# Attention probabilities in two f16 halves, turned by DMA, with the normalisation behind the product

**Profile.** How to read it: one execution, slowest core, us unless ns; L and a number is a source line. 1 busy time by engine, 2 the same in 40 slices (tenths; PEclk the granted TensorE clock), 3 DMA queues, 4 the chain that set the end, 5 groups by cost and what they waited for, 6 DMA issues and landing times.

```text
span 187.5 us, 5971 instructions; the slowest of 8 cores (186.1 to 187.5 us)
## 1 busy us (share of the span) xinstructions
PE 175.0 (93%) x2162; PEld 136.7 (73%) x2162; DVE 146.9 (78%) x500; ACT 123.9 (66%) x380; POOL 105.1 (56%) x155
## 2 busy tenths in 40 slices
...
DMA packets 7372, 13.23 MB, mean 71 GB/s; under 512 B 944, under 2 KB 5808, under 8 KB 7344
## 3 DMA queue, kind: packets, MB, share of 16 engines
...
## 4 chain that ended last, share of the span: by engine, by line
PE 81%; DVE 7%; issue 3%; DMA 3%; ACT 2%; POOL 1%; SPq 1%; POOLq 0%; DVEq 0%; ACTq 0%
PE psum L465 56%; PE psum L569 6%; PE psum L622 5%; PE psum L558 4%; PE psum L636 3%; DMA input_or_hT<-xT_dram 3%; PE psum L473 3%; DVE scores_or_probsT L966 3%; PE psum L611 3%; ACT input_or_hT L741 1%; DVE sidesT_lo L828 1%; DVE z L946 1%; POOL actT_lo L1081 1%; PE psum L544 1%; DVE bn L952 1%
## 5 line engine op out<-in xcount | busy, mean ns | idle before, releaser
L761 ACT ACTIVATE probs<-scores_or_probsT,minus_max 128x128 f32<-128x128 f32 x96 | 37.2, 391 | 5.6 <-DVE minus_max L966 5.5
L465 PE MATMUL psum<-actT_hi,w_sides_hi 128*128 128x256 f16 (+1 forms) x147 | 39.5, 271 | 1.2 <-POOL actT_lo L1081 1.2
L465 PE MATMUL psum<-actT_hi,w_sides_lo 128*128 128x256 f16 (+1 forms) x147 | 39.5, 270 | 0.0
L465 PE MATMUL psum<-actT_lo,w_sides_hi 128*128 128x256 f16 (+1 forms) x147 | 39.5, 270 | 0.0
L1143 POOL TENSOR_TENSOR probs<-probs,prob_scale 128x512 f32<-128x512 f32 x24 | 24.8, 1051 | 8.7 <-DVE prob_scale L999 8.5
L966 DVE CUSTOM_DVE_ANT_0 scores_or_probsT<-psum,edge_bias 128x128 f32<-128x128 f32 x96 | 21.4, 285 | 2.7 <-PE psum L611 2.4
L680 ACT ACTIVATE sidesT_hi<-psum 128x512 f16<-128x512 f32 x24 | 14.1, 591 | 14.1 <-PE psum L465 14.0
L828 DVE TENSOR_TENSOR sidesT_lo<-psum,sidesT_hi 128x512 f16<-128x512 f32 x24 | 16.1, 681 | 7.3 <-ACT sidesT_hi L680 7.3
L465 PE MATMUL psum<-x1T_hi,w_sides_hi 128*128 128x256 f16 x72 | 19.6, 273 | 0.0
L465 PE MATMUL psum<-x1T_lo,w_sides_hi 128*128 128x256 f16 x72 | 19.6, 273 | 0.0
L465 PE MATMUL psum<-x1T_hi,w_sides_lo 128*128 128x256 f16 x72 | 19.6, 273 | 0.0
...
## 6 DMA issues: line engine op xcount, KB each, us to landing
...
input_or_hT<-xT_dram SPq DMA_DIRECT2D x8, 192.0 KB, 4.6
x_nat<-x_dram SPq DMA_DIRECT2D x8, 192.0 KB, 3.8
...
probs<-weights_dram SPq DMA_DIRECT2D x4, 192.0 KB, 5.2
out_dram<-x SPq DMA_DIRECT2D x4, 192.0 KB, 2.2
```

What stands on the lines that cost most here:

```text
L465: last = pe.matmul(to, lhs(lh, t), rhs(rh, t), start=(t == 0 and k == 0), stop=(t == HC - 1 and k == 2))
L761: last = act.activation(probs[s][:, h, :], scores_or_probsT[s][:, h, :], ACT.Exp, bias=minus_max[s][:, h:h + 1], scale=-1.0, accum_out=row ...
```

**Starting point.**

| what | kernel before |
|---|---|
| runs, us | 189.96, 212.04, 212.78 |
| the profiled execution's span, us | 187.5 (cores 186.1 to 187.5) |
| granted TensorE clock, by core | 0.992 to 0.999 |
| TensorE busy, us (share) | 175.0 (93%) |
| VectorE | 146.9 (78%) |
| ScalarE | 123.9 (66%) |
| GpSimd | 105.1 (56%) |
| chain that ended last | PE 81%, DVE 7%, DMA 3% |

**Computes.**

```python
x = _layernorm(x + _L0_gnn_ref(x, adj, ...), axis=-1)   # x (64, 128, 384), adj (64, 128, 128)
x = _layernorm(x + _L1_gnn_ref(x, adj, Wq, Wk, Wv, bv, Wo, bo), axis=-1)
# _L0: two layers of masked graph attention, each
u = u_left * adj_tri + u_left * diag_mask + u_right * swapaxes(adj_tri)   # u_side = h (h W_side^T)^T / temper
attention = exp(u) * adj / (sum(exp(u) * adj) + 1e-10)
h = relu(layer_norm(attention @ (h @ W_lin.T + b_lin)))
# _L1: twelve heads of width 32
q, k, v = x @ Wq.T, x @ Wk.T, x @ Wv.T + bv
a = einsum('bnhd,bmhd->bhnm', q, k) * SCALE + adj
a = where(all(a == 0, axis=-1), -inf, a)
a = nan_to_num(softmax(a, axis=-1))                    # 12 x 128 x 128 for one graph
o = einsum('bhnm,bmhd->bnhd', a, v).reshape(B, N, 384)
return o @ Wo.T + bo
```

**Modification.** The exponentials are no longer scaled. ScalarE copies each third of them (four heads) to f16 and GpSimd subtracts, which gives a low half; both halves replace the scores in SBUF. SyncE then issues one transposing DMA for each third, SBUF to SBUF. The values are split in the same way, and the product with them takes three f16 terms, 36 matmuls for a graph in the place of 12 f32 ones. The factor of each row and head is spread over the 32 columns of the head, transposed by TensorE (three blocks), copied out of PSUM by ScalarE and multiplied into the product by VectorE. The low half of that product moves from VectorE to GpSimd. The whole TIMETABLE is in a new order, the loading of the weights too. The core of the diff:

```diff
+            def turn(n, k):
+
+                s = n % SETS
+                sp.wait_ge(p_lo_ready.sem, p_lo_ready.at(n, f"p_lo{k}"))
+                sp.dma_start_transpose(
+                    third_halves(probs_or_probsT[s], k).rearrange("p (t n) -> p t n", n=P),
+                    third_halves(scores_or_halves[s], k)).then_inc(turned[s], 16)
...
+            def inverse_T(n):
+
+                pe.wait_ge(own.sem, own.at(n, "prob_scale"))
+                transpose_rows(n, "invT", v_or_o[n % SETS])
...
-            def p_T(n, k):
-
-                pe.wait_ge(probs_scaled.sem, probs_scaled.at(n, f"p_scale{k}"))
-                bank_free(n, f"pT{k}")
-                for j in range(HB):
-                    last = pe.transpose(bank(n, f"pT{k}", j * P, (j + 1) * P), probs[n % SETS][:, k * HB + j, :],
-                                        ident[:, :])
+            def o_product(n):
+
+                s = n % SETS
+
+                pe.wait_ge(v_hi_ready.sem, v_hi_ready.at(n, "v_hi"))
+                pe.wait_ge(v_lo_ready.sem, v_lo_ready.at(n, "v_lo"))
+                bank_free(n, "oT")
+                pe.wait_ge(turned[s], turns(n))
+                to = bank(n, "oT")
+                for c in range(HC):
+                    probsT = third_halves(probs_or_probsT[s], c).rearrange("p (t g n) -> p t g n", t=2, g=GROUPS)
+                    for term, (v_half, p_half) in enumerate(((HI, HI), (HI, LO), (LO, HI))):
+                        for g in range(GROUPS):
+                            h = c * GROUPS + g
+                            last = pe.matmul(to[g * D:(g + 1) * D, c * P:(c + 1) * P],
+                                             v_halves[s][:, v_half, h * D:(h + 1) * D], probsT[:, p_half, g, :],
+                                             start=(term == 0), stop=(term == TERMS - 1))
                 last.then_inc(filled.sem, 1)
 
-            def o_product(n):
-
-                s = n % SETS
-
-                pe.wait_ge(act_took.sem, act_took.at(n, f"pT{THIRDS - 1}"))
-                pe.wait_ge(dve_took.sem, dve_took.at(n, "v"))
-                bank_free(n, "oT")
-                to = bank(n, "oT")
-                for h in range(HEADS):
-                    c, g = divmod(h, GROUPS)
-                    last = pe.matmul(to[g * D:(g + 1) * D, c * P:(c + 1) * P], v[s][:, h * D:(h + 1) * D],
-                                     scores_or_probsT[s][:, h, :], start=True, stop=True)
-                last.then_inc(filled.sem, 1)
...
-            def p_copy(n, k):
-
+            def p_hi(n, k):
+
+                s = n % SETS
                 act.wait_ge(min_ready.sem, min_ready.at(n, "min"))
-                copied(n, f"pT{k}", flat(scores_or_probsT[n % SETS][:, third_heads(k), :]), bank(n, f"pT{k}"))
+                act.wait_ge(probs_ready.sem, probs_ready.at(n, f"probs{k}"))
+                act.activation(third_halves(scores_or_halves[s], k)[:, 0:HB * P],
+                               flat(probs_or_probsT[s][:, third_heads(k), :]), ACT.Copy).then_inc(p_hi_ready.sem, 1)
...
                 dve.wait_ge(own.sem, own.latest((n, "live"), (n, "inverse")))
-                dve.scalar_tensor_tensor(out=prob_scale[s][:, :], in0=live[s][:, :],
-                                         scalar=1.0 / W_SCALE, in1=inverse_sum[s][:, :],
+                dve.wait_ge(v_lo_ready.sem, v_lo_ready.at(n, "v_lo"))
+                live_, inverse_ = (t[s][:, :].unsqueeze(2).to_broadcast([P, HEADS, D]) for t in (live, inverse_sum))
+                dve.scalar_tensor_tensor(out=v_or_o[s][:, :].rearrange("p (h d) -> p h d", d=D), in0=live_,
+                                         scalar=1.0 / W_SCALE, in1=inverse_,
                                          op0=ALU.mult, op1=ALU.mult).then_inc(own.sem, 1)
+
+            def o_scale(n):
+
+                o = v_or_o[n % SETS][:, :]
+                dve.wait_ge(act_took.sem, act_took.at(n, "invT"))
+                dve.wait_ge(filled.sem, filled.at(n, "oT"))
+                dve.tensor_tensor(o, bank(n, "oT", 0, H), o, ALU.mult).then_inc(dve_took.sem, 1)
...
-            def p_scale(n, k):
-
-                s = n % SETS
-
-                pool.wait_ge(own.sem, own.at(n, "prob_scale"))
-                pool.tensor_tensor(probs[s][:, third_heads(k), :], probs[s][:, third_heads(k), :],
-                                   prob_scale[s][:, third_heads(k)].unsqueeze(2).to_broadcast([P, HB, P]), ALU.mult)\
-                    .then_inc(probs_scaled.sem, 1)
+            def p_lo(n, k):
+
+                s = n % SETS
+
+                pool.wait_ge(p_hi_ready.sem, p_hi_ready.at(n, f"p_hi{k}"))
+                halves = third_halves(scores_or_halves[s], k)
+                pool.tensor_tensor(halves[:, HB * P:], probs_or_probsT[s][:, third_heads(k), :].rearrange("p h n -> p (h n)"),
+                                   halves[:, 0:HB * P], ALU.subtract).then_inc(p_lo_ready.sem, 1)
```

More of the change, by code:

```diff
@@ L45 @@
[L45 to L49, removed]
@@ L55 @@
[L55 to L59, removed]
@@ L65 @@
[L65 to L94, removed]
@@ L95 @@
-4:p_copy0 4:pT2 4:p_copy1 1:root_out 0:y 3:p_copy2 4:p_copy2 6:scores1 6:probs0 6:scores2 0:add 6:min 7:direct 4:oT 3:oT
-5:p_scale0 7:scores0 7:scores1 6:live 6:probs1 6:v 7:v 3:o_hi 3:o_lo 6:probs2 4:o_hi 5:p_scale1 6:inverse 7:probs0
-6:v_bias 6:prob_scale 3:y 5:p_scale2 5:residual 6:p_scale0 6:p_scale1 5:pT0 7:probs1 7:scores2 5:v 0:bn_out 6:pT0 5:pT1
-3:add 0:aggr_out 7:probs2 4:o_lo 7:min 7:inverse 6:p_copy0 0:var_out 7:live 2:bn_out 5:p_copy0 6:pT1 6:p_scale2 5:pT2
-7:prob_scale 0:root_out 6:pT2 5:v_bias 7:p_scale0 3:bn_out 6:p_copy1 7:v_bias 4:y 6:p_copy2 7:pT0 2:aggr_out 3:aggr_out
@@ new lines @@
+0:load_w3 0:load_w2 0:load_w4 0:w_lo1 0:w_lo0 0:x_hi 1:lin0 0:first_x_lo 0:w_hi3 3:x_hi 0:w_hi2 0:m0_0 0:w_lo3 0:m_hi0_0
+0:lin0 0:load_adj 0:w_lo2 3:load_adj 0:m_lo0_0 2:load_xT 0:u_first0 0:m0_1 3:x_lo 0:load_lin0_rows 0:w_hi4 2:x_hi
+1:u_first0 0:w_lo4 0:m_hi0_1 1:load_adj 0:lin_bias0 2:x_lo 0:m_lo0_1 0:m0_2 0:load_w10 1:masks 1:lin_bias0 0:m_hi0_2
+2:m0_0 0:m_lo0_2 2:m_hi0_0 0:u0 1:u0 0:masks 2:load_adj 0:mask0 0:side0 1:mask0 0:load_w9 0:exp0 1:side0 0:att0 1:exp0
+2:m_lo0_0 2:m0_1 1:att0 0:load_w7 0:ctx0 0:bn_ctx0 0:w_hi9 0:eps0 0:w_hi7 0:load_rows 1:ctx0 0:aggr_ctx0 2:m_hi0_1
@@ new lines @@
+0:root_ctx0 1:bn_ctx0 0:spread0 2:m0_2 3:lin0 0:scale0 0:load_w6 1:aggr_ctx0 0:shift_ctx0 2:masks 1:eps0 0:load_w11
+2:m_lo0_1 1:root_ctx0 1:spread0 0:norm0 1:scale0 1:shift_ctx0 0:zT 2:m_hi0_2 2:m_lo0_2 2:u_first0 1:norm0 1:zT
+3:u_first0 0:load_w8 0:relu 3:lin_bias0 0:load_w14 0:w_lo9 3:masks 2:u0 3:u0 0:h_hi 3:mask0 0:w_hi6 0:h_lo 3:side0
+1:relu 2:lin0 2:mask0 2:lin_bias0 0:lin1 2:side0 2:exp0 0:w_lo6 2:att0 0:load_x 2:ctx0 3:exp0 3:att0 3:ctx0 1:h_hi
+0:w_lo7 1:h_lo 0:load_w13 2:bn_ctx0 2:load_x 2:aggr_ctx0 3:bn_ctx0 0:edge_bias 0:m1_0 2:eps0 2:root_ctx0 3:aggr_ctx0
@@ new lines @@
+2:spread0 2:scale0 3:root_ctx0 1:edge_bias 0:w_hi8 3:eps0 0:w_hi10 3:spread0 2:shift_ctx0 0:m1_1 0:w_lo8 2:norm0
+0:m_hi1_0 0:load_w12 3:scale0 0:u_first1 3:shift_ctx0 2:zT 0:m1_2 0:lin_bias1 3:norm0 2:relu 5:load_xT 0:m_hi1_1
+0:m_lo1_0 2:h_hi 0:m_hi1_2 3:zT 0:m_lo1_1 1:lin1 1:u_first1 0:m_lo1_2 3:relu 3:h_hi 0:w_hi14 2:h_lo 3:h_lo 3:edge_bias
+1:u1 2:edge_bias 1:mask1 0:u1 0:w_hi12 1:side1 2:lin1 2:m1_0 7:load_xT 0:w_lo14 1:exp1 0:mask1 4:load_xT 0:side1 1:att1
+0:exp1 1:lin_bias1 1:load_x 2:m_hi1_0 5:load_adj 0:w_hi13 2:lin_bias1 0:att1 0:w_lo12 1:ctx1 0:ctx1 2:m1_1 1:bn_ctx1
@@ new lines @@
+2:m1_2 1:eps1 2:u_first1 1:aggr_ctx1 3:lin1 0:bn_ctx1 4:x_hi 0:aggr_ctx1 1:root_ctx1 0:eps1 1:spread1 0:root_ctx1 4:x_lo
+2:m_lo1_0 6:load_xT 0:spread1 0:scale1 1:scale1 2:m_hi1_1 1:shift_ctx1 2:m_lo1_1 0:shift_ctx1 3:u_first1 5:x_hi 1:norm1
+1:gain 0:w_lo10 2:m_hi1_2 2:m_lo1_2 1:sum 2:u1 4:load_adj 5:x_lo 3:lin_bias1 1:bn_sum 3:u1 0:norm1 0:gain 3:mask1 4:m0_0
+4:m_hi0_0 2:mask1 2:side1 0:w_hi11 3:side1 0:sum 1:aggr_sum 1:var_sum 4:m_lo0_0 0:bn_sum 6:x_hi 3:load_x 4:m0_1 3:exp1
+4:u_first0 0:aggr_sum 0:w_lo11 2:exp1 1:root_sum 0:var_sum 5:masks 1:x1 7:x_hi 3:att1 4:masks 7:load_adj 2:att1
@@ new lines @@
+4:m_hi0_1 4:m0_2 5:u_first0 0:root_sum 6:load_adj 6:x_lo 4:m_lo0_1 1:xT 3:ctx1 2:ctx1 5:load_x 4:m_hi0_2 1:xT_hi
+4:m_lo0_2 0:x1 1:xT_lo 3:bn_ctx1 4:u0 5:u0 2:bn_ctx1 0:xT 2:aggr_ctx1 4:lin0 3:aggr_ctx1 5:mask0 7:x_lo 5:side0 4:mask0
+4:side0 2:root_ctx1 2:eps1 3:root_ctx1 0:xT_hi 2:spread1 5:exp0 3:eps1 4:exp0 2:scale1 3:spread1 5:lin0 2:shift_ctx1
+4:lin_bias0 5:lin_bias0 2:norm1 3:scale1 5:att0 6:masks 0:xT_lo 6:m0_0 3:shift_ctx1 4:att0 0:w_lo13 4:ctx0 2:gain
+3:norm1 0:qk0 2:sum 4:bn_ctx0 2:bn_sum 2:aggr_sum 4:load_x 5:ctx0 4:aggr_ctx0 6:m0_1 3:gain 4:root_ctx0 4:eps0 6:m_hi0_0
@@ new lines @@
+7:masks 6:m_lo0_0 5:bn_ctx0 5:aggr_ctx0 6:m0_2 6:m_hi0_1 3:sum 0:qk_hi0 0:qk1 5:eps0 5:root_ctx0 4:spread0 0:qk2
+3:bn_sum 4:scale0 7:u_first0 5:spread0 4:shift_ctx0 3:aggr_sum 6:m_hi0_2 3:var_sum 6:m_lo0_1 4:norm0 4:zT 5:scale0
```

(74 more changed lines are left out.)

76 lines of the change are left out of this document (37 added, 39 removed).

**Effect.** Run time went up by 6.7%.

The changed kernel is slower: its runs stand to those of the kernel before as 1.0673, with a 95% interval of 1.0571 to 1.0776. In microseconds, 202.19 and 203.07 stand against 189.96. The profiled execution spans 200.5 us, against 187.5 before.

What follows compares the result with a forecast made beforehand. TensorE sets the late pace, with VectorE right behind capping the gain. From 189.96 us, about 3.5 of TensorE's 10.5 us saving survive and 2 us are given back: 188.5 us, range 183.5 to 205 us.

Steps and rivals of the forecast that it cites:

- VectorE stood close behind TensorE and would cap the gain: From 140 to 180 us, VectorE, busy 18.71 and 18.93 us of each 20, keeps TensorE's saving from all reaching the end.
- the size of VectorE's added work: VectorE's row factors grow from 12 to 384 columns: some 0.4 us more for a graph, 3 us in all.
- 4 or 5 us of room on VectorE: VectorE's idle 1 to 1.5 us in each 20 lets the late stretches shrink by 4 or 5 us at most.
- 3.5 us were entered: Of the 10.5 us off TensorE, about 3.5 us survive VectorE and the new order.
- GpSimd's new work: 24 passes stay near 1051 ns, 16 more over 384 columns add about 12 us, well inside GpSimd's idle time.
- TensorE's sum: TensorE loses 12.9 us of probability transposes and 6.3 of f32 product, gains 5.5 and 3.2: 10.5 us less.
- the new product: On TensorE, 288 short f16 matmuls, priced like the 288 of the score product: 5.5 us.
- the transposes of the factor: On TensorE, 24 transposes of the inverse sums, a quarter of 12.9 us: 3.2 us more.
- The 2 us given back for the longer end: A graph's longer last chain, with a DMA of about 5.2 us and little TensorE work to fill the wait, costs 2 us.
- The slower side: Slower by over 2%, chance 0.34; its strongest way was slow transposing DMAs, ending the kernel near 204 us.
- a queue of transposing DMAs: Transposing DMAs run one after the other, far below the rate of plain ones, so the kernel ends near 204 us.
- 96 us of DMAs in 70 us: 24 transposing DMAs at 4 us each take 96 us, more than the some 70 us in which they can run.

**Why the prediction was wrong.**

The main cause of the measured outcome: the change took the pace from TensorE and gave it to VectorE, which was already 94 to 99% busy between 120 and 180 us, and loaded VectorE with 10.6 us more (146.9 to 157.5). Its work left at 120 us grew by 12.3 us, and the span by 13.0. It is shown by cutting VectorE's reduction over the scores, 13.9 us that the change had left alone, to 1.3 us in both kernels: the changed kernel became 7.4 us faster (ratio to the kernel before 1.0673 to 1.0285), the kernel before did not move (0.9992). Only once VectorE leads does a saving there show. Some 3 of the 7.4 us may come from the shorter chain of each graph, an estimate from 1.6 us a graph.

- That VectorE stood close behind TensorE and would cap the gain was read rightly, from 18.71 and 18.93 us of 20. The step that failed is the size of VectorE's added work, taken as 3 us, 0.4 us for a graph, by the length of a 512-column pass that reads PSUM; it measured 10.6 us. The factor spread over 384 columns took 1097 ns where 12 columns had taken 278, 6.6 us in all, and the search for live rows grew by 2.3 us with no change in the code. The sum also took more than its own terms gave: 4 or 5 us of room on VectorE less the 3 us leave 1 or 2 us of gain, and 3.5 us were entered.
- The reason for that size was not in the forecast at all: GpSimd's new work, 24 passes as long as before and 12 us of new ones, was called harmless because GpSimd had idle time. It was 19.9 us: the 24 passes took 29.1 us in place of 24.8, the 16 new ones 15.0. And VectorE's passes with two inputs in SBUF stretch beside GpSimd's wide passes. The same factor pass took 0.52 us beside one-column work of GpSimd and 1.28 us beside its 384-column passes. With GpSimd's 24 subtractions replaced by memsets, the mean factor pass fell from 1097 to 674 ns, the live-row pass from 433 to 175 ns, and the kernel to a ratio of 1.0387. The Trainium skill (GPSIMD Engine Reference, Specifications) says that GpSimd's interfaces to SBUF are shared with VectorE, and that instructions with two SBUF inputs contend; by that, the trace agrees, with 0.52 and 1.28 us.
- With the factor written for 12 columns the kernel stood at 1.0387 too, and with that and the memsets together at 194.54 and 195.19 us. So the wide factor and GpSimd's new load carry 7 to 8 us of the loss. How much of GpSimd's part comes through VectorE's stretched passes and how much by the wait for the halves themselves, no run parts.
- TensorE's sum, 10.5 us less, was right in its parts: the new product took 5.5 us as priced, and the transposes of the factor 4.1 us where 3.2 had been taken. TensorE's busy time fell by only 2.8 us, since its other products took some 7 us more while the clock was granted at 0.83 in the first 20 us and 0.90 in the last 21 (the three groups of side products went from 39.5 to some 40.5 us each, the three of the linear product from 15.6 to 16.2, the three of the output product from some 6.8 to some 7.4). And what was saved did not reach the end: between 140 and 180 us TensorE stood idle for 8.2 us. From 140 us on it waited 4.6 us for VectorE's low halves of queries and keys, 2.7 us for VectorE's factor, and 4.4 us for GpSimd's low half of the product with the values, a pass that the change had moved there from VectorE.
- The 2 us given back for the longer end were more than was needed: from the start of the last exponential to the end it was 17.1 us before and 18.0 after.
- The slower side was given a chance of 0.34 and a time of 204 us, close to what came, but by a cause that the runs refute: a queue of transposing DMAs. Each landed in 3.2 us (median), TensorE waited 0.3 us for them, and without them the kernel took 201.77 to 204.19 us (1.0701). That the 204 us lay so near the outcome was luck. Nor do they follow from the terms given: 96 us of DMAs in 70 us are 26 us too many, which on top of 188.5 us come near 214 us. The Trainium skill (Advanced Engine Details and Errata, X-Bar Transpose (TRN2)) puts transposing DMAs at the speed of plain ones. The trace has no plain copy of that kind beside them; its nearest pair is 3.2 us for a turn of 128 x 1024 f16 values, 256 KB, and 2.1 us for a store of 192 KB.
- Part of the loss is not settled. VectorE's total with the reduction cut was 146.4 us, that of the kernel before, and yet the changed kernel took 194.39 to 195.83 us. Some 5 us lie elsewhere. The nearest candidate is GpSimd: in that kernel it was busy 19.64 us of the 20 from 160 us on, and TensorE still waited 4.3 us for its low halves of the product with the values. No run cut both engines' work there. The others are the longer chain of a graph, the new order, or its start (on core 3 the first real product at 10.35 us in place of 7.24, the first row maximum at 90.9 us in place of 88.1). Bringing the first product forward alone won nothing (1.0375). The new steps in one translation of the old order took 223.77 us, which does not clear the new order of a share.
